# Attention step: where the chunks of maxima stand in a tile, and which PSUM banks they and the row of maxima use

## What was changed

Four things move. In a tile that has a chunk, its two matmuls stand ahead of the scores, and on ScalarE its absolute value ahead of the exponential. The chunks use banks 5, 6 and 7 as one ring in the order of their matmuls, where the differences all used bank 6 and the sums banks 7 and 5 in turn. The row of maxima goes to bank 3, which the scores of the last tile use, and no longer to bank 7. The chunks stand at tiles 0, 1, 3, 4, 6, 7, 9 and 10, and the negation at tile 11.

```diff
--- before.py
+++ after.py
@@ -41,11 +41,12 @@
 MN = JQ * len(MCH)
 LOWEST = -3.0e38
 AHEAD = 2
-MAX_AT = [0, 1, 2, 5, 6, 7, 8, 9]
-NEGATE_AT = 10
+MAX_AT = [0, 1, 3, 4, 6, 7, 9, 10]
+NEGATE_AT = 11
 KEY_SUMS_AT = [(0, 1), (0, 4), (1, 1)]
 ROW_AT = 3
 FIRST_ROW = (1, 3)
+ROW_BANK, FIRST_ROW_BANK = 3, 7
 LAG = 3
 VALUES_AT = {t: [t - LAG] for t in range(LAG + 2, LT)} | {LAG: [], LAG + 1: [0, 1]}
 LOW_DVE = [1, 4, 7, 10]
@@ -278,9 +279,9 @@
 
             return k1[:, b * LK:b * LK + PK], k1[:, b * LK + LK - PK:b * LK + LK]
 
-        def dve_bank(c):
-
-            return (7, 5)[c % 2]
+        def chunk_bank(c, own):
+
+            return 5 + (2 * c + own) % 3
 
         acc = psum[:, 4, 0:JQ * AW].rearrange("p (j d) -> p j d", j=JQ)
 
@@ -511,19 +512,21 @@
                                                  ACT.Copy).then_inc(q_rot_high[a], 1)
 
             def exponentials(l):
-                def max_row(it):
+                def max_row(it, at=ROW_BANK):
                     act.wait_ge(row_ready[l], it + 1)
-                    nc.scalar.activation(q2[D:V1, ds(it * QB, QB)], psum[D:V1, 7, :], ACT.Copy).then_inc(row_set[l], 1)
-
-                def chunk(it, c, first=False, at=6):
+                    nc.scalar.activation(q2[D:V1, ds(it * QB, QB)], psum[D:V1, at, :], ACT.Copy).then_inc(row_set[l], 1)
+
+                def chunk(it, c, first=False, at=None):
 
                     act.wait_ge(dif_ready[l], it * MN + c + 1)
                     if not first or c >= 4:
                         act.wait_ge(mx_read[l], it * MN + c - 3)
-                    nc.scalar.activation(dif_abs[:, c % 4, 0:MW], psum[:, at, 0:MW], ACT.Abs).then_inc(dif_set[l], 1)
+                    nc.scalar.activation(dif_abs[:, c % 4, 0:MW], psum[:, chunk_bank(c, 0) if at is None else at, 0:MW], ACT.Abs).then_inc(dif_set[l], 1)
 
                 def step(it, more=True, last=False):
                     for t in range(LT):
+                        if t in MAX_AT and more:
+                            chunk(it + AHEAD, MAX_AT.index(t))
                         act.wait_ge(st_ready[l], it * LT + t + 1)
                         if 4 <= t < LT - 1:
 
@@ -531,8 +534,6 @@
                             act.wait_ge(pv_done[l], it * LT + t - 3)
                         nc.scalar.activation(exp_f[SLOT_OF[t]][0:ROWS[t]], psum[0:ROWS[t], BANK_OF[t], :],
                                              ACT.Exp).then_inc(exp_done[l], 1)
-                        if t in MAX_AT and more:
-                            chunk(it + AHEAD, MAX_AT.index(t))
                         if t == ROW_AT and not last:
                             max_row(it + 1)
 
@@ -540,7 +541,7 @@
                 for n in range(AHEAD):
                     for c in range(MN):
                         if (n, c) == FIRST_ROW:
-                            max_row(0)
+                            max_row(0, at=FIRST_ROW_BANK)
                         chunk(n, c, first=n == 0, at=first_banks(n, c)[0])
                 with act.Fori(0, STEPS - AHEAD) as it:
                     step(it)
@@ -832,39 +833,42 @@
                 rotated(H * TH - 1)
 
             def attention(l):
-                def max_chunks(it, c, first=False, row=None):
+                def max_chunks(it, c, first=False):
 
                     for own in range(2):
                         read, ready = ((dif_set, dif_ready), (mx_read, sum_ready))[own]
-                        at = first_banks(it, c)[own] if first else (6, dve_bank(c))[own]
+                        at = first_banks(it, c)[own] if first else chunk_bank(c, own)
                         if not first:
-                            pe.wait_ge(read[l], it * MN + c - own)
+                            if own and c:
+                                pe.wait_ge(dif_set[l], it * MN + c)
+                            elif not own:
+                                pe.wait_ge(mx_read[l], it * MN + max(c - 1, 0))
                         elif it * MN + c >= 3:
                             pe.wait_ge(read[l], it * MN + c - 2)
-                        if own and row is not None:
-                            pe.wait_ge(row_set[l], row)
                         j = c // len(MCH)
                         pe.matmul(psum[:, at, 0:MW], q1[:, ds(it * QB + j * P, P)],
                                   (k_dif, k_sum)[own][:, ds(it // 8 * PK + MCH[c % len(MCH)], MW)],
                                   start=True, stop=True).then_inc(ready[l], 1)
 
-                def max_row(it, taken):
+                def max_row(it, first=False, at=ROW_BANK):
 
                     pe.wait_ge(max_ready[l], it + 1)
-                    if taken is not None:
-                        pe.wait_ge(mx_read[l], taken)
+                    if not first:
+                        pe.wait_ge(exp_done[l], (it - 1) * LT)
                     for j in range(JQ):
-                        last = pe.matmul(psum[D:V1, 7, j * P:j * P + P], negm[:, j:j + 1], identb[:, :],
+                        last = pe.matmul(psum[D:V1, at, j * P:j * P + P], negm[:, j:j + 1], identb[:, :],
                                          start=True, stop=True)
                     last.then_inc(row_ready[l], 1)
 
-                def scores(it, t, first):
+                def scores(it, t, first, last):
                     if 3 <= t < LT - 1:
                         pe.wait_ge(exp_done[l], it * LT + t - 2)
                     elif t < 3 and not first:
                         pe.wait_ge(exp_done[l], it * LT + t - 3)
                     if t == 0:
                         pe.wait_ge(row_set[l], it + 1)
+                    if t == LT - 1 and not last:
+                        pe.wait_ge(row_set[l], it + 2)
                     keys = it // 8 * LK + t * P
                     out = psum[0:ROWS[t], BANK_OF[t], :]
                     pe.matmul(out, k1[:, ds(keys, ROWS[t])], q1[:, ds(it * QB, QB)], start=True, stop=False)
@@ -894,15 +898,12 @@
                     last.then_inc(pv_done[l], 1)
 
                 def step(it, first=False, more=True, last=False):
-                    before = len([t for t in MAX_AT if t < ROW_AT])
-                    reused = before + before % 2
                     for t in range(LT):
-                        scores(it, t, first)
                         if t in MAX_AT and more:
-                            c = MAX_AT.index(t)
-                            max_chunks(it + AHEAD, c, row=it + 2 if c == reused else None)
+                            max_chunks(it + AHEAD, MAX_AT.index(t))
+                        scores(it, t, first, last)
                         if t == ROW_AT and not last:
-                            max_row(it + 1, (it + AHEAD) * MN + before if more else STEPS * MN)
+                            max_row(it + 1, first=first)
                         if t < LAG:
                             if not first:
                                 values(it - 1, LT - LAG + t)
@@ -918,10 +919,11 @@
                 for n in range(AHEAD):
                     for c in range(MN):
                         if (n, c) == FIRST_ROW:
-                            max_row(0, None)
+                            max_row(0, first=True, at=FIRST_ROW_BANK)
                         max_chunks(n, c, first=True)
                 pe.wait_ge(mx_read[l], AHEAD * MN)
                 pe.wait_ge(dif_set[l], AHEAD * MN)
+                pe.wait_ge(row_set[l], 1)
                 pe.wait_ge(kd_set[l], BATCH)
                 pe.wait_ge(ks_set[l], BATCH)
                 step(0, first=True)
@@ -1208,7 +1210,7 @@
                         if t - 1 in LOW_DVE:
                             low(it, LOW_DVE.index(t - 1))
                         if t in MAX_AT and more:
-                            chunk(it + AHEAD, MAX_AT.index(t), dve_bank(MAX_AT.index(t)))
+                            chunk(it + AHEAD, MAX_AT.index(t), chunk_bank(MAX_AT.index(t), 1))
                         if t == NEGATE_AT and more:
                             maxima(it + AHEAD)
 
```

## The program it belongs to

```python
q_r = jnp.einsum('bshq,hqr->bhsr', q_big, W_qr)
k_r = jnp.einsum('bld,hdr->bhlr', kv_rope, W_kr)
scores = jnp.einsum('bhsr,bhlr->bhsl', q_r, k_r)
attn = jax.nn.softmax(scores, axis=-1)
ctx_c = jnp.einsum('bhsl,bld->bhsd', attn, kv_rope)
...
x = x + _L0_xattn_ref(_layernorm(x), ctx_512, ...)
x = x + _L0_ffn_ref(_layernorm(x), ...)
x = x + _L1_xattn_ref(_layernorm(x), ctx_512, ...)
x = x + _L1_ffn_ref(_layernorm(x), ...)
```

## Where the time went without the edit

| what | before |
|---|---|
| time, median of 3 runs | 1631.86 us (1631.86 to 1631.97) |
| the profiled execution, its own time | 1630.55 us |
| its span | 1628.3 us |
| TensorE (PE) busy | 1481.2 us, 91% |
| VectorE (DVE) busy | 968.1 us, 59% |
| ScalarE (ACT) busy | 977.8 us, 60% |
| GpSimd (POOL) busy | 823.6 us, 51% |
| granted TensorE clock, mean | 0.978 |
| granted clock from 350 to 450 us | 1.00 |
| in those 100 us busy: PE, DVE, ACT, POOL | 95.03, 50.94, 72.63, 62.86 us |

### One profiled run, no edit

How to read it: one execution, slowest core, us unless ns; L and a number is a source line. 1 busy time by engine, 2 the same in 40 slices (tenths; PEclk the granted TensorE clock), 3 DMA queues, 4 the chain that set the end, 5 groups by cost and what they waited for, 6 DMA issues and landing times.

```text
span 1628.3 us, 47917 instructions
## 1 busy us (share of the span) xinstructions
PE 1481.2 (91%) x15842; PEld 884.4 (54%) x15842; DVE 968.1 (59%) x2718; ACT 977.8 (60%) x1807; POOL 823.6 (51%) x708
## 2 busy tenths in 40 slices
PE   6987999999999999776999899999999999889998
PEld 6532555555555556635455355555555555674554
DVE  6387554554554554789999655455455555485565
ACT  2455777777777776364455677777777777651111
POOL 5003666666666667000999656666666666650000
PEclk9998999999999999999999899999999999988999
DMA  8010000000000000400000100000000000110000
GB/s 269 22 57 1 1 0 0 0 0 0 0 0 0 0 0 2 181 1 11 1 1 1 54 0 0 0 0 0 0 0 0 0 0 0 46 71 1 1 14 14
DMA packets 5850, 30.44 MB, mean 19 GB/s; under 512 B 841, under 2 KB 2889, under 8 KB 3625
## 3 DMA queue, kind: packets, MB, share of 16 engines
q1 hardware_dynamic: 5796, 29.70, 5.2%
HBM read 28.65 MB, written 1.05 MB: 18 GB/s over the span
## 4 chain that ended last, share of the span: by engine, by line
POOL 45%; issue 27%; PE 15%; DVE 9%; ACT 2%; POOLq 1%; DMA 1%; SPq 0%; DVEq 0%; ACTq 0%
POOL r_w L390 36%; POOL r_w L401 4%; PE psum L1037 2%; PE psum L1038 2%; PE psum L1039 2%; POOL r_w L405 2%; POOL r_ctx L401 2%; PE psum L1070 1%; DMA r_w<-in_kcos 1%; PE psum L1073 1%; PE psum L1072 1%; DVE pr L1147 1%; POOL r_ctx L405 1%; PE psum L729 1%; POOL xT L383 1%
## 5 line engine op out<-in xcount | busy, mean ns | idle before, releaser
L390 POOL TENSOR_TENSOR r_w<-pr 128x512 bf16<-128x512 f32 x512 | 575.1, 1133 | 383.3 <-ACT pr L532 377.0
L532 ACT ACTIVATE pr<-psum 128x512 f32<-128x512 f32 x768 | 458.7, 597 | 238.9 <-PE psum L871 156.5
L888 PE MATMUL psum<-v,pr 128*128 (+1 forms) x3072 | 371.7, 193 | 15.4 <-DVE r_ctx L1200 13.9
L892 PE MATMUL psum<-v,r_w 128*128 (+2 forms) x3328 | 382.1, 192 | 0.0
L890 PE MATMUL psum<-v,pr 128*128 (+1 forms) x3072 | 354.2, 194 | 0.0
L888 PEld LDWEIGHTS psum<-v,pr 128*128 128x128 bf16 x3072 | 288.6, 97 | 120.0 <-issue 68.3
L870 PE MATMUL psum<-r_q,k 128*128 (+2 forms) x832 | 316.5, 380 | 2.6 <-DVE mxp L1170 2.3
L871 PE MATMUL psum<-r_q,k 65*128 (+2 forms) x832 | 317.6, 382 | 0.0
L890 PEld LDWEIGHTS psum<-v,pr 128*128 128x128 bf16 x3072 | 281.4, 97 | 50.7
L892 PEld LDWEIGHTS psum<-v,r_w 128*128 128x128 bf16 (+1 forms) x3328 | 308.3, 98 | 0.0
L1170 DVE CUSTOM_DVE_ANT_0 r_w<-psum,r_w 128x401 bf16<-128x401 f32 x512 | 294.5, 578 | 0.0
(11 more groups left out here) (250 smaller groups left out, 2373.6 us busy)
## 6 DMA issues: line engine op xcount, KB each, us to landing
r_q<-in_wq SPq DMA_DIRECT2D x2, 2048.0 KB, 21.5
r_q<-in_kcq SPq DMA_DIRECT2D x2, 1536.0 KB, 20.7
r_w<-in_ff SPq DMA_DIRECT2D x3, 1024.0 KB, 8.6
r_q<-in_down SPq DMA_DIRECT2D x2, 1088.0 KB, 9.7
r_w<-in_gate SPq DMA_DIRECT2D x2, 1056.0 KB, 6.0
r_q<-in_up SPq DMA_DIRECT2D x2, 1056.0 KB, 6.8
r_ctx<-in_wo SPq DMA_DIRECT2D x1, 2048.0 KB, 31.5
r_q<-in_wo SPq DMA_DIRECT2D x1, 2048.0 KB, 13.0
```

The costliest lines, as they stand in the source:

```text
L390: nc.gpsimd.tensor_tensor(exp_low[0:rows, slot, :], exp_f[slot][0:rows], exp_high[slot][0:rows], ALU.subtract).then_inc(low_pool[l], 1)
L532: nc.scalar.activation(exp_f[SLOT_OF[t]][0:ROWS[t]], psum[0:ROWS[t], BANK_OF[t], :], ACT.Exp).then_inc(exp_done[l], 1)
L888: pe.matmul(psum[:, 4, at:at + V1], high, vt[:, 0:V1], start=t == 0 and j == 0, stop=False, skip_group_check=True)
L892: last = pe.matmul(psum[:, 4, at:at + V1], low, vt[:, 0:V1], start=False, stop=t == LT - 1, skip_group_check=True)
```

## Expected

TensorE's list bounds the attention steps: 13.3 us of work plus 0.5 us of gaps makes 13.8 us, 2.05 us less a step. Over sixty steps that saves 123 us, giving 1509 us, range 1486 to 1560 us.

## On the chip

New time over old: 0.9275, so faster.

| what | before | after |
|---|---|---|
| time, median | 1631.91 us (1631.86 to 1644.0, 4 runs) | 1519.06 us (1505.44 to 1521.04, 4 runs) |
| ratio | 1 | 0.9275, 95% interval 0.9217 to 0.9333 |
| the profiled execution, its own time | 1630.55 us | 1505.44 us |
| its span | 1628.3 us | 1503.2 us |
| ScalarE busy in 350 to 450 us | 72.63 us | 87.34 us |

The change made the kernel 7.2% faster.

The account below looks back on a forecast made before the run.

Parts of the forecast that it names:

- The main cause: Attention steps: TensorE's list bounds them; of 15.85 us a step 2.5 us are gaps, most of whose causes go.
- The sum: Attention step: 13.3 us of work plus 0.5 us of gaps left makes 13.8 us, 2.05 us less.
- The row's wait: Row of maxima: TensorE waited 0.46 us a step for VectorE to leave bank 7; bank 3 avoids this.
- The banks: Chunks: each difference waited in bank 6 for ScalarE's absolute value, 0.21 us in one tile; the change removes this.
- The chunk at tile 3: Tile 3: its chunk gives VectorE time to divide the outputs before the values need bank 4; no separate size.
- The rival: ScalarE's absolute value delays exponentials in eight tiles, 0.50 us each: about 2 us a step, some 1750 us; slower: 0.04.

## Looking back

### Why the prediction was right, and where it was not

**The main cause.** The kernel's attention steps were bound by TensorE's list, with 2.6 us of gaps in 15.91 us (means over many steps), and the change took 2.10 us of them away, 126 us over 60 steps; the two spans differ by 125.1 us. The part that weighs most is the order in a tile, chunk ahead of scores on TensorE and absolute value ahead of exponential on ScalarE: with the order alone put back the kernel took 1599.15 us, only 2.2% under the kernel before, and a step took 15.23 us, 1.42 us more than with the whole change. With the new order VectorE gets tile 1's chunk 1.0 us earlier (0.74 us after the tile's score load, not 1.75), and has the outputs and the low parts ready before TensorE asks for them. Waits for these two are 1.0 us of the 1.42 us; 0.4 us at the loop's head are not explained.

**The sum came out.** The forecast counted bare work from tiles with no gap (0.80 us without a chunk, 1.14 us with one, 13.3 us a step), left 0.5 us of gaps and came to 13.8 us a step; the trace after has 13.81. The 13.3 us are shown by rows. The 0.5 us were a guess without a row behind it: the size was right, but the gaps stand at the loop's head (0.24 us) and at the row (0.22 us), not around the outputs. The time, 1519.06 us, lies 10 us over the forecast of 1509 and within 1486 to 1560; the profiled execution took 1505.44 us. What parts the executions of the kernel after by some 14 us was not found out. The mean granted clock alone does not: one execution took 1518.13 us at 0.976, the profiled one 1505.44 us at 0.976.

**The row's wait: right as a cause in the full change, overstated on its own.** The forecast put 0.46 us a step and some lateness on the row's wait for bank 7. With the row's bank changed alone the step fell by 0.12 us, to 15.79: the next wait, for VectorE's outputs, ended 2.24 us after tile 3's scores in both kernels and hid the rest. With the row put back into bank 7 in the finished kernel the step grew by 1.01 us. A wait has no price of its own when another one stands right behind it.

**The banks: this step failed in part.** The forecast said that each difference waited in bank 6 for the absolute value of the chunk before, which stood behind an exponential, and read 0.21 us of it in one tile. It counted on the ring, whose banks had their last reader a chunk back, and on the absolute value running beside the scores, without parting the two. The bubbles were there, in four tiles of a step and 1.04 us together, and the finished kernel has none of them. But the ring did not end them: with the old banks put back the kernel took 1516.3 us, no more than with the ring, and its step was 0.12 us longer, all at the loop's head. With the absolute value behind the exponential, the ring saved 0.10 us of a 15.33 us step. What the forecast did not see is that the order also sets when VectorE is done: with it put back, TensorE waited 0.44 us for the outputs at tile 4 and 0.56 us for a low part at tile 7. The Trainium skill, Perfetto Trace Analysis, section Optimization Strategy, says of such consistent bubbles that they can mean too little SBUF or PSUM for the next tile. Here three banks in rotation instead of fixed ones gave 0.12 us a step, and the order gave 1.42 us.

**The chunk at tile 3: right.** It was to give VectorE time for the outputs. With the positions put back the kernel took 1565.04 us and 14.77 us a step, 0.96 us more. TensorE waited at tile 4 until 0.26 us after VectorE's multiply of the outputs, 0.62 us a step; the other 0.34 us came at the loop's head and were not explained.

**The rival: it did not happen.** Eight absolute values of 0.50 us were to hold up the exponentials and end at 1750 us. In the trace after the chunk's matmuls come first, so the absolute value (385.43) runs while TensorE makes the scores, and the exponential follows at 385.95. ScalarE is busy 87% of the time from 350 to 450 us, and its idle time ahead of exponentials fell from 238.9 to 90.1 us. It had the room.

**The parts do not add up.** Putting back order, row's bank, positions and ring singly costs 1.42, 1.01, 0.96 and 0.12 us a step, 3.51 us together, where all four are worth 2.10 us. Done in a row from the kernel before, row's bank gave 0.12 us, positions 0.46, ring 0.10 and order 1.42. So 1.42 us is what the order gives as the last part; as the first it was not run. Whether TensorE's half or ScalarE's half of the order does it was not tried; of the 1.0 us by which VectorE gets the chunk earlier, 0.58 us are already there in TensorE's load of the difference. That the late VectorE is the link is read from the timelines, not from a run that moves VectorE's work alone.

### What to carry to other kernels

Where one engine's list bounds the kernel and waits in several places, first count its bare work from tiles without a gap; that number, not the sum of the named waits, tells what can be had. Then move first the work whose reader feeds the most others: here a chunk's two matmuls taken ahead of the scores, and its 0.5 us absolute value ahead of the exponential, freed a third engine a microsecond earlier. Try parts of a change together as well as alone, since a part worth 0.12 us alone can be worth 1 us in company. Take a step's length as a mean over many steps: one step of the kernel before was 0.06 us short of the mean.

### What the runs showed that was not expected

VectorE's subtraction of a low part, both inputs in SBUF, takes 0.69 us, and 1.48 us when it comes 0.11 us behind GpSimd's of the same kind. With the order in a tile put back and all else as in the kernel after, VectorE's mean over 256 was 916 ns, against 710 ns in the kernel after, so the order alone adds 53 us to VectorE's time; GpSimd's mean rose from 1044 to 1178 ns. With the order put back:

```profile
L391 POOL TENSOR_TENSOR r_w<-pr 128x512 bf16<-128x512 f32 x512 | 595.7, 1178 | 323.4 <-ACT pr L533 323.2
L1191 DVE TENSOR_TENSOR r_w<-pr 128x512 bf16<-128x512 f32 x256 | 234.4, 916 | 27.5 <-ACT pr L533 27.5
```

In the kernel before it was GpSimd that paid: 1133 ns on the mean, and VectorE's 709. There VectorE starts first, and GpSimd's two subtractions behind it take 2.44 us:

```profile
391.77 0.69 DVE L1189 TENSOR_TENSOR r_w<-pr 128x512 bf16<-128x512 f32 x1
```

```profile
391.91 2.44 POOL L390 TENSOR_TENSOR r_w<-pr 128x512 bf16<-128x512 f32 x2 [1.42 <-ACT pr L532]
```

In the kernel after the two hardly overlap, and both take their short time: VectorE 0.69 us from 390.31, GpSimd 2.18 us for two from 390.92.

The Trainium skill, SBUF — State Buffer, section Who interferes with whom, says that a VectorE instruction with two inputs in SBUF contends with a GpSimd instruction that reads SBUF, and that the order of issue decides which one blocks. The 1.48 us against 0.69 us with VectorE second, and the 2.44 us against 2.18 us with GpSimd second, agree with it. So the order of work on TensorE and ScalarE decided a contest between two other engines.
